# Sandwich block on eight cores: the last three column tiles of the first product taken row by row, with masks worked ahead

**Profile.** How to read it: one execution, slowest core, us unless ns; L and a number is a source line. 1 busy time by engine, 2 the same in 40 slices (tenths; PEclk the granted TensorE clock), 3 DMA queues, 4 the chain that set the end, 5 groups by cost and what they waited for, 6 DMA issues and landing times.

```text
span 1061.5 us, 22809 instructions; the slowest of 8 cores (1052.9 to 1061.5 us)
## 1 busy us (share of the span) xinstructions
PE 978.8 (92%) x9168; PEld 865.1 (82%) x9168; DVE 461.6 (43%) x777; ACT 322.5 (30%) x928; POOL 87.6 (8%) x166
## 2 busy tenths in 40 slices
PE   2569999998999999999984999899999999999995
PEld 1458888887888888888873888688888888888884
DVE  6986666668666666665664560000000000004434
ACT  4871111111111111111454673122222222225554
POOL 0021000000000000000010001100000101010000
PEclk9999999999999999999996999999999999999998
DMA  8999999999999999998899862974433349758996
GB/s 271 324 271 254 252 254 242 245 241 249 272 244 231 226 231 228 231 237 200 194 274 292 278 234 37 165 121 69 65 67 68 66 71 158 164 88 268 327 331 258
DMA packets 41080, 220.22 MB, mean 207 GB/s; under 512 B 5248, under 2 KB 5776, under 8 KB 22800
## 3 DMA queue, kind: packets, MB, share of 16 engines
q0 software_dynamic: 21680, 84.46, 44.8%
q1 hardware_dynamic: 16704, 117.51, 33.4%
q10 hardware_dynamic: 2592, 16.78, 3.8%
HBM read 252.86 MB, written 33.55 MB: 270 GB/s over the span
## 4 chain that ended last, share of the span: by engine, by line
PE 81%; DMA 10%; DVE 5%; issue 2%; ACT 1%; POOL 0%; DVEq 0%; SPq 0%; ACTq 0%; POOLq 0%
PE pm L322 78%; DMA wr<-bu 5%; DVE bnst L452 3%; DMA stage<-mw 2%; PE pt L308 2%; DMA mo<-x 1%; PE pm L384 1%; DMA stage<-xmid 1%; DVE psj L476 1%; PE pk L359 0%; DMA y<-stage 0%; ACT fm L733 0%; DVE stage L603 0%; DVE wr L467 0%; POOL wr L247 0%
## 5 line engine op out<-in xcount | busy, mean ns | idle before, releaser
L322 PE MATMUL pm<-wr,fm 128*128 128x256 bf16 x7936 | 894.1, 274 | 22.6 <-DMA wr<-bu 15.5
L322 PEld LDWEIGHTS pm<-wr,fm 128*128 128x128 bf16 x7936 | 772.4, 98 | 118.5 <-issue 26.4
L740 ACT ACTIVATE junk<-mo 128x256 bf16<-128x256 bf16 x128 | 53.4, 417 | 374.9 <-DVE mo L496 374.7
L476 DVE TENSOR_REDUCE psj<-stage 128x64 bf16<-128x2048 int32 x64 | 146.0, 2281 | 4.4 <-DMA stage<-mw 3.7
L583 DVE TENSOR_REDUCE st<-acc 128x2 f32<-128x32 f32 x8 | 1.5, 186 | 324.7 <-ACT junk L767 324.7
L761 ACT ACTIVATE mo<-pm 128x256 bf16<-128x256 f32 x128 | 49.0, 383 | 277.3 <-PE pm L384 277.3
L496 DVE SCALAR_TENSOR_TENSOR mo<-pm,mo 128x256 bf16<-128x256 f32 x128 | 54.2, 424 | 132.1 <-PE pm L322 132.0
L490 DVE TENSOR_TENSOR wr<-wr,bm 128x1024 int32<-128x1024 int32 x64 | 78.4, 1225 | 6.7
L247 POOL DMA_DIRECT2D wr<-bu x60 | 33.1, 568 | 440.3 <-PE pm L384 359.5
L247 POOL DMA_DIRECT2D wr<-bw x64 | 34.6, 557 | 411.8 <-PE pm L322 312.9
L733 ACT COPY fm<-pt 128x1024 bf16<-128x1024 bf16 x64 | 61.6, 1017 | 4.7 <-PE pt L308 3.8
(11 more groups left out here) (69 smaller groups left out, 334.7 us busy)
## 6 DMA issues: line engine op xcount, KB each, us to landing
stage<-mw SPq DMA_DIRECT2D x64, 1024.0 KB, 13.5
wr<-bw POOLq DMA_DIRECT2D x64, 512.0 KB, 24.7
wr<-bu POOLq DMA_DIRECT2D x60, 512.0 KB, 12.5
mo<-x SPq DMA_DIRECT2D x16, 1024.0 KB, 16.2
stage<-x SPq DMA_DIRECT2D x16, 1024.0 KB, 10.4
xmid<-stage ACTq DMA_DIRECT2D x16, 1024.0 KB, 11.5
stage<-xmid POOLq DMA_DIRECT2D x8, 1024.0 KB, 13.9
fm<-xmid POOLq DMA_DIRECT2D x8, 1024.0 KB, 13.6
```

The source lines that it names most:

```text
L322: ins = e.matmul(bank[:, 0:NS], fm[:, i * 4096 + k * 128:i * 4096 + (k + 1) * 128], slot(4 * t + c)[:, u * NS:(u + 1) * NS], start=(k == 0 ...
L476: e.tensor_reduce(out=psj[:, (q % 4) * 64:(q % 4 + 1) * 64], in_=mslot(q).rearrange("p (g w) -> p g w", w=32), axis=AX.X, op=ALU.add).then ...
L740: e.activation(junk[:, :], moblk(j, i), AF.Square, accum_out=accq(j, i)).then_inc(a_q, 1)
```

**Starting point.**

| | us |
|---|---|
| median of 3 runs | 1067.32 (1066.76 to 1068.29) |
| the profiled execution | 1063.0 |
| span of its slowest core | 1061.5 (cores: 1052.9 to 1061.5) |
| TensorE busy | 978.8 (92%) |
| VectorE busy | 461.6 (43%) |
| ScalarE busy | 322.5 (30%) |

**Reference program.**

```python
bm = mask.reshape(Nb, 32, Kb, 32).sum(axis=(1, 3)) > 0        # 128 x 128 blocks of 32 x 32
w = (weight.reshape(Nb, 32, Kb, 32) * bm[:, None, :, None]).reshape(4096, 4096)
x = x + LN(einsum('bsk,nk->bsn', LN(x), w) + bias)            # x: 8192 x 4096, LN over the 4096
h = LN(x)
top1 = argmax(h @ gate_w.T + expert_bias)                     # 4 experts
base = h @ W_up.T
delta = ((h @ lora_A[e].T) @ lora_B[e]) for e = top1          # rank 8
x = x + LN(base + delta)
```

**Patch.** The order of the first product becomes 13 whole column tiles and then `ALAST`, the 24 blocks of tiles 13, 14 and 15 taken together by token tile, so that row 0 is complete after 5 blocks of it instead of after the first block of tile 15. In column tiles 9 to 12 five chunks of mask are summed, added up and applied instead of four; of the last four chunks, those of tile 15, the last sums and all applications stand in the first four blocks of `ALAST`. The statistics of the first layer norm in the middle are taken for each row by itself (they were for rows 3 to 7 together). The middle is a loop of eight equal rounds: four blocks for every row between its transposes, its gate and the next row's. The transposes of z have places of their own (`ZT`) instead of inside the blocks of the second product's tile 0. The first 24 blocks of the second product have another order: the last block of its tile 0 stands at place 18 (was 20), of tile 1 at 19 (22), of tile 2 at 23 (23). The first two rows of x wait for the application of the last masks instead of their sums.

```diff
--- before.py
+++ after.py
@@ -26,15 +26,20 @@
 NCH = JN * KC // CK
 RING = 12
 HEAD = 6
-
-FIRST = [(0, 0), (1, 0), (0, 1), (1, 1), (2, 0), (2, 1)] + [(j, i) for i in range(2, 5) for j in range(3)] + \
-    [(0, 5), (1, 5), (0, 6), (2, 5), (1, 6), (0, 7), (2, 6), (1, 7), (2, 7)]
+LEAD = 9
+JA = 13
+
+ALAST = [(13, 0), (14, 0), (13, 1), (14, 1), (15, 0), (15, 1), (13, 2), (14, 2), (15, 2), (13, 3), (14, 3), (15, 3),
+         (13, 4), (14, 4), (15, 4), (13, 5), (13, 6), (13, 7), (14, 5), (15, 5), (14, 6), (15, 6), (14, 7), (15, 7)]
+FIRST = [(0, 0), (0, 1), (0, 2), (0, 3), (1, 0), (1, 1), (0, 4), (1, 2), (1, 3), (1, 4), (0, 5), (1, 5),
+         (2, 0), (2, 1), (0, 6), (1, 6), (2, 2), (2, 3), (0, 7), (1, 7), (2, 4), (2, 5), (2, 6), (2, 7)]
+NA = len(ALAST)
 LAST = [(12, 0), (13, 0), (15, 0), (12, 1), (13, 1), (14, 0), (15, 1), (14, 1), (12, 2), (13, 2), (15, 2), (14, 2)] + \
     [(j, i) for i in range(3, 8) for j in (12, 13, 14, 15)]
 XBUF = [0, 1, 2, 0, 3, 1, 4, 0, 5, 1, 2, 3, 4, 0, 5, 1]
 PARTS = [1] * 14 + [2, 2]
 XUSE = [XBUF[:n].count(XBUF[n]) for n in range(16)]
-ATTN = [(j, i) for j in range(JN) for i in range(TC)]
+ATTN = [(j, i) for j in range(JA) for i in range(TC)] + ALAST
 FFN = FIRST + [(j, i) for j in range(3, 12) for i in range(TC)] + LAST
 NB = len(ATTN)
 POS = {(3, j, i): s for s, (j, i) in enumerate(ATTN)}
@@ -42,11 +47,14 @@
 TILE_END = [max(POS[3 if t < JN else 5, t % JN, i] for i in range(TC)) + 1 for t in range(2 * JN)]
 TILE_HEAD = [min(POS[3 if t < JN else 5, t % JN, i] for i in range(TC)) for t in range(2 * JN)]
 ROW_END = [max(POS[5, j, i] for j in range(JN)) for i in range(TC)]
-TR_A = [5, 7, 10, 13, 16, 19, 21, 24]
-TR_B = [6, 8, 11, 14, 17, 20, 22, 25]
-SQ_A = [0, 0, 0, 9, 12, 15, 18, 21]
-SQ_B = [0, 0, 0, 10, 13, 16, 19, 22]
-GATE = [7, 9, 12, 15, 18, 21, 23, 26]
+EV = [5, 6, 7, 8, 9, 11, 13, 14, 15, 17, 18, 19, 21, 22, 23] + [24] * 10
+BK = [5, 5, 6, 7, 8, 8, 9, 11, 13, 13, 14, 15, 17, 17, 18, 19, 21, 21, 22, 23, 25, 26, 26, 27, 29, 30, 30, 31, 33,
+      34, 34, 35, 37, 38]
+ROW_ATTN = [max(POS[3, j, i] for j in range(JN)) for i in range(TC)]
+TR_A = [8, 12, 16, 20, 24, 28, 32, 37]
+TR_B = [9, 13, 17, 21, 25, 29, 33, 38]
+GATE = [12, 16, 20, 24, 28, 32, 36, 40]
+ZT = [13, 17, 21, 25, 29, 33, 37, 41]
 
 
 def build_program():
@@ -211,7 +218,7 @@
                 for h in range(2):
                     s = (i % 2) * 2 + h
                     if i < 2:
-                        e.wait_ge(v_seg, NCH - 3 + s)
+                        e.wait_ge(v_wm, NCH - 3 + s)
                     else:
                         e.wait_ge(v_n3, 2 * (i - 2) + h + 1)
                         e.wait_ge(a_sq3, 2 * (i - 2) + h + 1)
@@ -375,8 +382,6 @@
                         else:
                             e.wait_ge(d_w[(4 * t + c) % RING], w_cnt(4 * t + c))
                     acc_chunk(pm[s % 4], t, i, c, False)
-                    if j == 0 and c == 1:
-                        z_transpose(i)
                 if j == 0:
                     e.wait_ge(v_zt, i + 1)
                 if s == TILE_HEAD[t]:
@@ -405,8 +410,25 @@
             mask_groups(0)
             mask_groups(1)
             e.wait_ge(a_tev, 4 * TC)
-            for j in range(JN):
+            def middle(p):
+                for r in range(TC):
+                    if p == TR_A[r]:
+                        e.wait_ge(v_n3, 2 * r + 1)
+                        transposes(TC + r, mo[:, r * 4096:(r + 1) * 4096], (0, 1))
+                    if p == TR_B[r]:
+                        e.wait_ge(v_n3, 2 * r + 2)
+                        transposes(TC + r, mo[:, r * 4096:(r + 1) * 4096], (2, 3))
+                    if p == ZT[r]:
+                        z_transpose(r)
+                    if p == GATE[r]:
+                        if r == 0:
+                            e.wait_ge(d_ag, 16)
+                            e.wait_ge(v_bm, NCH)
+                        gates(r)
+
+            for j in range(JA):
                 q = 4 * (j + 1)
+                g = 5 * (j - LEAD) + 4 * LEAD + 5
                 if j < HEAD:
                     head_chunk(j, 0, -1, -1)
                     head_chunk(j, 1, 4 * j + 2, 0)
@@ -420,28 +442,18 @@
                         mask_groups(q + i - 4)
                     if j == HEAD and i < 2:
                         mask_groups(q + i)
-                    elif j >= HEAD and i % 2 == 0 and q + 1 + i // 2 < NCH:
+                    elif HEAD <= j < LEAD and i % 2 == 0:
                         mask_groups(q + 1 + i // 2)
-                    if j == JN - 1:
-                        for r in range(TC):
-                            mid_tensor(e, r, i, transposes, gates)
+                    if j >= LEAD and i in (0, 2, 3, 5, 7):
+                        mask_groups(g + (0, 0, 1, 2, 0, 3, 0, 4)[i])
+            for p, (j, i) in enumerate(ALAST):
+                attn_block(j, i)
+                if p in (0, 2, 3):
+                    mask_groups(NCH - 3 + (0, 0, 1, 2)[p])
+                middle(p)
             for n, (j, i) in enumerate(FFN):
                 ffn_block(j, i)
-                for r in range(TC):
-                    mid_tensor(e, r, 8 + n, transposes, gates)
-
-        def mid_tensor(e, r, p, transposes, gates):
-            if p == TR_A[r]:
-                e.wait_ge(v_n3, 2 * r + 1)
-                transposes(TC + r, mo[:, r * 4096:(r + 1) * 4096], (0, 1))
-            if p == TR_B[r]:
-                e.wait_ge(v_n3, 2 * r + 2)
-                transposes(TC + r, mo[:, r * 4096:(r + 1) * 4096], (2, 3))
-            if p == GATE[r]:
-                if r == 0:
-                    e.wait_ge(d_ag, 16)
-                    e.wait_ge(v_bm, NCH)
-                gates(r)
+                middle(NA + n)
 
         def vector_prog(e):
             def ln1_stats(c, h):
@@ -497,27 +509,25 @@
                                        in1=moblk(j, 7),
                                        op0=ALU.mult, op1=ALU.add, accum_out=accs(j, i)).then_inc(v_ev, 1)
 
-            def ln2(g):
-                i, n = LN2_SET[g]
-                e.wait_ge(v_ev, POS[3, JN - 1, i + n - 1] + 1)
-                e.wait_ge(a_q, POS[3, JN - 1, i + n - 1] + 1)
-                e.reduce_sum(st2[:, 0:16].rearrange("p (f i) -> p f i", i=8)[:, :, i:i + n],
-                             acc_v[:, :, i:i + n, :], axis=AX.X).then_inc(v_s2, 1)
-                e.wait_ge(v_s2, 4 * g + 1)
-                e.tensor_mul(s2(VAR, i, n), s2(SUM, i, n), s2(SUM, i, n)).then_inc(v_s2, 1)
-                e.wait_ge(v_s2, 4 * g + 2)
-                e.scalar_tensor_tensor(s2(VAR, i, n), in0=s2(SQ, i, n), scalar=float(D), in1=s2(VAR, i, n),
+            def ln2(i):
+                e.wait_ge(v_ev, ROW_ATTN[i] + 1)
+                e.wait_ge(a_q, ROW_ATTN[i] + 1)
+                e.reduce_sum(st2[:, 0:16].rearrange("p (f i) -> p f i", i=8)[:, :, i:i + 1],
+                             acc_v[:, :, i:i + 1, :], axis=AX.X).then_inc(v_s2, 1)
+                e.wait_ge(v_s2, 4 * i + 1)
+                e.tensor_mul(s2(VAR, i, 1), s2(SUM, i, 1), s2(SUM, i, 1)).then_inc(v_s2, 1)
+                e.wait_ge(v_s2, 4 * i + 2)
+                e.scalar_tensor_tensor(s2(VAR, i, 1), in0=s2(SQ, i, 1), scalar=float(D), in1=s2(VAR, i, 1),
                                        op0=ALU.mult, op1=ALU.subtract).then_inc(v_s2, 1)
 
-            def ln2_r(g):
-                i, n = LN2_SET[g]
-                e.wait_ge(a_sd2, g + 1)
-                e.reciprocal(s2(R, i, n), s2(SD, i, n)).then_inc(v_s2, 1)
+            def ln2_r(i):
+                e.wait_ge(a_sd2, i + 1)
+                e.reciprocal(s2(R, i, 1), s2(SD, i, 1)).then_inc(v_s2, 1)
 
             def residual(i, h):
                 n = (i % 2) * 2 + h
                 e.wait_ge(d_xr[n], 16 * (i // 2 + 1))
-                e.wait_ge(v_s2, 4 * min(i, 3) + 4)
+                e.wait_ge(v_s2, 4 * i + 4)
                 e.scalar_tensor_tensor(out=xhalf(i, h), in0=mohalf(i, h), scalar=s2(R, i, 1),
                                        in1=xhalf(i, h), op0=ALU.mult, op1=ALU.add,
                                        accum_out=hs3[:, 4 * i + h:4 * i + h + 1]).then_inc(v_res, 1)
...
@@ -654,7 +664,7 @@
                     mask_sum(q + i + 1)
                 mask_apply(q + i)
             mask_sum(q + 4)
-            for j in range(HEAD, JN - 1):
+            for j in range(HEAD, LEAD):
                 q = 4 * (j + 1)
                 for i in range(TC):
                     evict(j, i)
@@ -662,61 +672,68 @@
                         mask_apply(q + i // 2)
                         if j == HEAD and i == 0:
                             mask_sum(q + 1)
-                    elif q + 2 + i // 2 < NCH:
+                    else:
                         mask_sum(q + 2 + i // 2)
-            J = JN - 1
+            for j in range(LEAD, JA):
+                q = 5 * (j - LEAD) + 4 * LEAD + 4
+                evict(j, 0)
+                mask_apply(q)
+                evict(j, 1)
+                mask_sum(q + 2)
```

(177 more changed lines are left out.)

**Forecast.** TensorE was taken to bound the kernel, its idle time in the middle being what can be won. About 25 us of loss shrink to about 13, new waits included: 1067.3 - 12 = 1055 us, range 1045 to 1067.

**Outcome.** The edit hardly moved the run time (+0.4%).

| | before | after |
|---|---|---|
| median of 16 runs, us | 1068.09 | 1071.97 |
| ratio after / before | | 1.004 (95% interval 1.0028 to 1.0052) |
| the profiled execution, us | 1063.0 | 1076.2 |
| span of its slowest core, us | 1061.5 | 1074.7 |
| TensorE busy, us | 978.8 | 981.0 |

The change made the kernel 0.4% slower. The forecast was 1055 us, range 1045 to 1067, so the measured time lies above it. The ratio is of the executions in the faster of the chip's two states, and the profiled one after is the slowest of those, 4.3 us above the median, so that its waits may be larger than a typical execution's.

A forecast was written before the change was run, and what follows sets the result against it.

The forecast's parts named there:

- TensorE's idle time in the middle: Where first product, layer norms and second product meet, TensorE idles 23 us; this is what can be won.
- the fourth weight tile of the second product: In the middle, it loads over five blocks, 17.5 us, instead of three: most of the last 4.5 us go.
- 25 us of loss: Middle before the change: 23 us idle plus about 2 us from the granted clock of 0.72; shrinks to about 13.
- 5 for tile 15: Column tile 15 may load weights only when tile 12 is done, four blocks (14 us) ahead: some 5 us.
- 5 for the transfers of the middle: Middle moves about 42 MB in 150 us, 280 GB/s against 292 at share 1.00: some 5 us of new waits.
- 2 for the masks: Masks worked ahead raise traffic of four column tiles from about 224 to 258 GB/s: some 2 us of new waits.
- the exchange start a column tile earlier: In the middle, the exchange of x starts about a column tile earlier; no separate size given.
- The way to the other side: DMA saturates in mask stage and rounds: 3 us per row, 2 per column tile, some 32 us, 1074 us; slower 0.13.

**Why the forecast of a gain was wrong.**

**The main cause.** Two stretches of the changed kernel wait for weights: the first product's tiles 14 and 15 arrive too late for their use, and the second product's first three tiles arrive in one burst on top of the exchange of x (its reload and the store of the sum to xmid). With next to no weights loaded for tiles 14 and 15 the changed kernel took 1058.99 us, 0.9929 of the kernel before instead of 1.004: 12 us. With next to no stores to xmid it took 1049.90 us, 0.9845: 21 us, where the same cut in the kernel before was worth 13 us (0.9875). The losses, 12 us and 7 to 8 us of worse contention, are more than what the new order won.

**What was right, and how much was won.** The forecast said that TensorE's idle time in the middle is what moves, and that the fourth weight tile of the second product, loaded over five blocks instead of three, would no longer be waited for. The 4.5 idle us between 645 and 675 us are gone. TensorE had also waited some 7 us per core for the transposes' copies, for the z transpose and for the gates (3.1 us of it for ScalarE's copies); in four equal blocks a round none of these is left. Together some 12 us of waits went. The forecast needed twice that. It started from 25 us of loss (23 idle), added 12 us of new waits (5 for tile 15, 5 for the transfers of the middle, 2 for the masks) and still came to 13, so that all but about 1 us of the old loss had to go. The 11.0 us of waits for the second product's first three tiles did not go.

**The step that failed: the transfers of the middle, put at 5 us.** The forecast divided 42 MB by 150 us, got 280 GB/s against 292 at a full DMA, and took 5 us of waits for it. On the slowest core they are 18.6 us after the change, all of them at these three tiles, and the granted clock falls to 0.77 behind them. Two things are wrong in that step. First, the average is not where the wait is. Three merged tiles hold the whole ring, so that no weight load is issued from 457 to 533 us, and the DMA share is 0.75 from 495 to 525 us; then it is 1.01 and 1.03 in the two windows in which TensorE is idle for 18.6 us. Second, a byte is not a byte. The queues between 485 and 620 us after the change (packets, MB, share of 16 engines' time) show it:

```profile
q1 hardware_dynamic: 1728, 12.58, 32.1%
q0 software_dynamic: 1728, 6.29, 30.5%
q10 hardware_dynamic: 2016, 14.68, 27.0%
```

q0 carries the weights here, read as float32 and counted as the bfloat16 that is written: 6.29 MB in 30.5% of 135 us are 153 GB/s of full DMA time. q1 carries the reload of x, 290 GB/s, and q10 the stores to xmid, 403 GB/s. A counted MB of weights costs 1.9 times one of x and 2.6 times one of a store. At these rates the forecast's 42 MB (16.8 MB each of x and xmid, four weight tiles of 2.1 MB) take about 155 us of DMA time by estimate, which is more than its 150 us and not 4% less. A row's exchange of 2.1 MB each way takes 12 to 13 us of that time by the same estimate and leaves some 4 to 5 us of a round of about 17 us for weights, while the three tiles of the burst took 41 us.

The forecast also had the exchange start a column tile earlier. The stores did: the first to xmid was issued at 484.4 us instead of 512.8 on the slowest cores. But the last was issued at 626.4 us instead of 628.7. Stretched over the rounds, the exchange still lay under the weights of the first three tiles.

**Tile 14 was missing.** The forecast put 5 us on the fact that tile 15's weights are issued four blocks (14 us) ahead of their use. Issued at 454.40 us, the last chunk landed at 475.8; VectorE masks in order between its evictions, and TensorE stood 5.4 us at this one place, about as forecast. The step that was left out: working the masks ahead uses up the lead of the weights. With five chunks a tile, VectorE reaches tile 14's first chunk two blocks into column tile 12, the tile at whose start that load is issued. Before, a tile's weights had a whole column tile, 28 us, to land. VectorE waits for them, its sums of masks come late, and TensorE waits 2.8 us more for these, so that it stood 8.3 us from 435 to 495 us, with a granted clock of 0.89 behind that. Loading masks of half the size took away the waits for sums of masks and half of VectorE's waits for weights, and brought 1.004 to 1.0009; TensorE's longest wait, at tile 15, stayed (5.6 us). So the rate of transfers, on which the forecast laid the mask stage's loss of 2 us, is the smaller part (about 3 us), and the lead is the larger. How much of the 12 us is the lateness of the two tiles and how much their traffic was not isolated. Masks ahead alone, in the old order of blocks, cost 2.7 us (ratio 1.0025).

**The way to the other side came near by its number only.** The forecast named 1074 us, if every row waited 3 us and every one of the four column tiles with masks ahead 2 us for transfers. Measured were 1072 us, but TensorE was busy without a gap from 345 to 435 us on the slowest core, where three of these tiles lie, and its waits in the rounds were five, all for three weight tiles.

**Issue time is not the cause by itself.** With next to no stores to xmid, the three tiles were issued as late as after the change (from 532 us) and were waited for at most 1.3 us. With the stores in place and tiles 13 and 14 ended earlier, their successors were issued 11 and 12 us earlier and the time stayed (1.0031, interval 1.0013 to 1.0050).

**The sum.** On the slowest cores of the profiled executions TensorE's idle time in the middle adds up: 12 us won, 8.3 lost at tiles 14 and 15, 7.6 lost at the second product's first three tiles, 4 us more in all. By the cuts it is about 12 us won, 12 lost at tiles 14 and 15 and 7 to 8 lost in the exchange, 7 to 8 us slower; 4.3 were measured. That difference lies within the intervals of the runs and in clock and neighbour effects that were not taken apart.

**What to carry to other kernels.**

A buffer ring sets how early the next loads can start; before tiles are merged, count the slots that they hold and when the first comes free, and when work is moved ahead, check that its other input arrives as far ahead. A mean rate below the limit proves nothing, as 280 GB/s against 292 did here: set the transfers of each stretch beside that stretch's time, in DMA time of each queue rather than in bytes. A kernel that is measured by its slowest core loses by what only half of the cores show.

**What the runs showed of the hardware.**

**The spans of neighbouring cores go against each other.** Over 15 executions of the changed kernel the spans of the two cores of each pair (0 and 1, 2 and 3, 4 and 5, 6 and 7) are 11.5 us apart on average, and when one is longer the other is shorter: correlation -0.65 to -0.67 in all four pairs, -0.02 on average between cores of different pairs. Which of the two is late changes from one execution to the next (the even one in 22 of 60). In the kernel before it is the same with a mean gap of 8.6 us, and with the merged tiles in the other order the gap is 16.8 us (correlation -0.91 to -0.97): the mean of all cores was then 1056.3 us, below the 1057.4 of the kernel before in the same session, and the kernel was still slower, since the late core of each pair sets it. With next to no weights for tiles 14 and 15 the mean gap was 4.6 us, over three executions. These figures are worked out from the core spans of the executions.

The Trainium skill, in "HBM Reference", Specifications (TRN2), says that the two cores of a pair share one memory domain and its bandwidth. The pairs in the spans agree with that; no run here had one core of a pair idle, so that the sharing itself was not isolated.

**One queue's traffic slows another's.** Weights are issued by GpSimd, x by the sync queue and xmid by ScalarE's. With the stores to xmid cut, a weight chunk's median load between 485 and 620 us fell from 34.6 to 17.2 us. The Trainium skill, in "DMA: Bandwidth & Descriptors", Rules for kernel authors, says that spreading transfers over the issuing engines doesn't help bandwidth, because all run on the same 16 DMA engines. The trace agrees in that the stores of one queue held up the loads of another; spreading itself was not tried.

**The clock adds to a wait.** On the slowest core after the change, TensorE was busy 3.24 of 10 us from 590 to 600 us and its granted clock there was 0.50, the lower of its two levels (1.2 GHz):

```profile
590.00:600.00 10.00, 3.24 (x15) 2.06 (x16) 0.00 (x0) 0.00 (x0) 0.00 (x0) 0.50 1.03 270
600.00:610.00 10.00, 10.00 (x128) 8.91 (x127) 6.43 (x14) 5.99 (x13) 0.00 (x0) 0.91 1.02 197
```

It had been busy for only 1.03 us of the 5 us before this, and in the 10 us after it the mean was back at 0.91.
